# Staging the turned columns: four buffers of 512 KB in place of two of 1 MB

**Trace summary.** How to read it: one execution, slowest core, us unless ns; L and a number is a source line. 1 busy time by engine, 2 the same in 40 slices (tenths; PEclk the granted TensorE clock), 3 DMA queues, 4 the chain that set the end, 5 groups by cost and what they waited for, 6 DMA issues and landing times.

```text
span 1384.5 us, 17725 instructions
## 1 busy us (share of the span) xinstructions
PE 1225.8 (89%) x6014; PEld 966.9 (70%) x6014; DVE 1158.2 (84%) x1092; ACT 908.2 (66%) x1057; POOL 214.0 (15%) x270
## 2 busy tenths in 40 slices
PE   4686788989997999999995697979899999999997
PEld 4575677777885666666663575757678888888886
DVE  4476788888983999999999586868788888899997
ACT  3454555667774656566564576767787777777875
POOL 0000000000000000111111858485720000000000
PEclk8689999999998999999997898989999999999999
DMA  9999999978760636455456877877759999699993
GB/s 378 418 413 378 354 341 353 356 296 335 280 236 9 235 121 233 146 182 197 142 216 246 317 273 280 304 275 300 277 204 360 377 365 379 242 359 386 394 382 141
DMA packets 72244, 397.44 MB, mean 287 GB/s; under 512 B 6400, under 2 KB 19456, under 8 KB 50176
## 3 DMA queue, kind: packets, MB, share of 16 engines
q1 hardware_dynamic: 53952, 342.24, 65.1%
q10 hardware_dynamic: 14144, 46.14, 8.3%
q0 software_dynamic: 4096, 8.40, 1.8%
HBM read 325.45 MB, written 71.30 MB: 287 GB/s over the span
## 4 chain that ended last, share of the span: by engine, by line
PE 44%; DVE 6%; POOL 6%; issue 6%; ACT 3%; DMA 2%; ACTq 0%; DVEq 0%; POOLq 0%
PE ps L493 9%; PE ps L494 9%; PE ps L498 9%; POOL work L1239 6%; PE ps L599 3%; PE ps L601 3%; PE ps L600 3%; PE ps L602 3%; PE ps L583 3%; DMA work<-scaled_rows,near_idx 2%; DVE top_val L1038 2%; DVE top_idx L1041 2%; ACT work L871 1%; DVE low L979 1%; ACT high L736 1%
## 5 line engine op out<-in xcount | busy, mean ns | idle before, releaser
L979 DVE TENSOR_TENSOR low<-stream,high 128x1024 fp32r<-128x1024 f32 x384 | 455.6, 1219 | 44.9 <-ACT high L736 34.3
L736 ACT ACTIVATE high<-stream 128x1024 fp32r<-128x1024 f32 x384 | 400.3, 1057 | 99.3 <-PE ps L498 87.4
L493 PE MATMUL ps<-high,op_hi 128*128 128x512 f32 x768 | 308.9, 402 | 42.3 <-ACT high L736 42.0
L494 PE MATMUL ps<-high,op_lo 128*128 128x512 f32 x768 | 302.9, 394 | 0.0
L498 PE MATMUL ps<-low,op_hi 128*128 128x512 f32 x768 | 240.2, 394 | 15.3 <-DVE low L979 15.3
L493 PEld LDWEIGHTS ps<-high,op_hi 128*128 128x128 f32 x768 | 146.7, 191 | 75.0 <-ACT high L736 43.2
L803 ACT ACTIVATE stream<-ps 128x1536 f32<-128x1536 f32 (+1 forms) x96 | 125.7, 1311 | 110.7 <-PE ps L602 75.6
L467 PE MATMUL ps<-ident,stream 128*128 128x128 f32 x1024 | 148.0, 301 | 47.4 <-ACT work L712 38.7
L1239 POOL DMA_INDIRECT work<-scaled_rows,near_idx x128 | 172.6, 1349 | 88.0 <-issue 39.6
L498 PEld LDWEIGHTS ps<-low,op_hi 128*128 128x128 f32 x768 | 145.4, 190 | 49.2 <-DVE low L979 18.7
L467 PEld LDWEIGHTS ps<-ident,stream 128*128 128x128 f32 x1024 | 134.1, 157 | 63.0 <-ACT work L712 44.0
(11 more groups left out here) (114 smaller groups left out, 1421.6 us busy)
## 6 DMA issues: line engine op xcount, KB each, us to landing
stream<-adjT SPq DMA_DIRECT2D x104, 2048.0 KB, 7.7
stream<-in_adj SPq DMA_DIRECT2D x32, 2048.0 KB, 15.0
adjT<-work ACTq DMA_DIRECT2D x40, 1024.0 KB, 8.3
stream<-in_adj SPq DMA_DIRECT2D x24, 1024.0 KB, 5.8
adjT<-stream SPq DMA_DIRECT2D x24, 1024.0 KB, 6.6
stream<-adjT SPq DMA_DIRECT2D x4, 1024.0 KB, 7.0
xs<-in_x SPq DMA_DIRECT2D x8, 256.0 KB, 15.0
scaled_rows<-work ACTq DMA_DIRECT2D x4, 512.0 KB, 6.4
```

Source lines behind the costliest of these rows:

```text
L493: mm(bank(par), op_hi[op][:, cols], a_hi, start=s == 0 and m == 0, stop=False)
L494: mm(bank(par), op_lo[op][:, cols], a_hi, start=False, stop=False)
L736: act_fn(high[:, s % RING, :], stream[:, UNITS[k][s // SPU], (s % SPU) * SW:(s % SPU + 1) * SW], ACT.Copy).then_inc(high_made, 1)
L979: v.tensor_tensor(low[:, s % RING, :], stream[:, UNITS[k][s // SPU], (s % SPU) * SW:(s % SPU + 1) * SW], high_f[:, s % RING, :], ALU.subtr ...
```

**Old kernel.**

| | before |
|---|---|
| median of 3 runs | 1387.06 us (1379.95 to 1388.11) |
| profiled execution, its own time | 1386.26 us |
| span of the profiled execution | 1384.5 us |
| TensorE busy | 1225.8 us (89%) |
| VectorE busy | 1158.2 us (84%) |
| ScalarE busy | 908.2 us (66%) |
| HBM traffic over the span | 287 GB/s |
| ScalarE's copy to `work` (L712), x80 | 81.9 us busy, 98.3 us idle before it |
| stores `adjT<-work`, x40 | 1024 KB each, 8.3 us from issue to landing |

**Reference program.**

```python
def _lap_mul(A, x):
    d = 1.0 / jnp.sqrt(jnp.sum(A, axis=-1))
    return d[:, None] * (A @ (d[:, None] * x))

# layer 0
z = leaky_relu(_lap_mul(A, x) @ W1 + b1, 0.1)
sq = jnp.sum(z * z, axis=-1)
d2 = jnp.maximum(sq[:, None] + sq[None, :] - 2.0 * (z @ z.T), 0.0)
S = jnp.exp(-jnp.sqrt(d2 + 1e-10) / 2.0)
S = jnp.where(ranks < 4, S, 0.0)          # the 4 nearest rows of each row
x = layernorm(x + (_lap_mul(S + A, x) @ W2 + b2))
# layer 1
h = relu(A @ (x @ W1) + b1)
h = relu(A @ (h @ W2) + b2)
x = layernorm(x + h)
```

**Change tried.** The tile `work` (2 x 1 MB) is seen as four pieces of 512 KB. One sub (128x1024 fp32) fills a piece, and its store is issued right after its copy; before, two subs filled a half of `work` and one store carried both. A copy waits for the store of the sub four before it (before: the first sub of a group waited for the store of the group two before it). Four semaphores count the stores in place of two, and each reader of `adjT` or user of `work` waits for those that it needs.

```diff
-STORES = [(c, t) for c in range(NC) for t in range(NGRP) if (c, TURN_GROUPS[c][t]) not in LATER]
-STORED_BY = [[sum(cc <= c and w % 2 == i for w, (cc, _) in enumerate(STORES)) for i in range(2)] for c in range(NC)]
+STAGED = 4
+STORES = [(c, s) for c in range(NC) for s in range(SUBS) if (c, TURN_GROUPS[c][s // SPG]) not in LATER]
+STORED_BY = [[sum(cc <= c and w % STAGED == i for w, (cc, _) in enumerate(STORES)) for i in range(STAGED)] for c in range(NC)]
...
+        staged = work[:, :, :].rearrange("p b (h n) -> p (b h) n", h=2)
...
-                for i in range(2):
+                for i in range(STAGED):
                     sp.wait_ge(turned_stored[i], 16 * STORED_BY[c][i])
...
-                        w = STORE_NO[c, grp]
-                        if s % SPG == 0 and w >= 2:
+                        w = STORE_NO[c, s]
+                        if w >= STAGED:
 
-                            act.wait_ge(turned_stored[w % 2], 16 * (w // 2))
-                            cc, tt = STORES[w - 2]
-                            if SPG * tt in EARLY_AT[cc]:
-                                act.wait_ge(low_made, EARLY_AT[cc][SPG * tt + SPG - 1] + 1)
-                        buf = work[:, w % 2, s % SPG * SW:(s % SPG + 1) * SW]
+                            act.wait_ge(turned_stored[w % STAGED], 16 * (w // STAGED))
+                            cc, ss = STORES[w - STAGED]
+                            if ss in EARLY_AT[cc]:
+                                act.wait_ge(low_made, EARLY_AT[cc][ss] + 1)
+                        buf = staged[:, w % STAGED, :]
                         act.wait_ge(turned, n + 1)
                         act_fn(buf.rearrange("p (m i) -> p m i", m=SB), turned_now, ACT.Copy).then_inc(turned_out, 1)
                         act.wait_ge(turned_out, copied_before(n + 1))
-                        if s % SPG == SPG - 1:
-                            to = TURN_GROUPS[c][grp] * GW
-                            act.dma_start(adjT[c, :, to:to + GW], work[:, w % 2, :]).then_inc(turned_stored[w % 2], 16)
+                        to = TURN_SUBS[c][s] * SW
+                        act.dma_start(adjT[c, :, to:to + SW], buf).then_inc(turned_stored[w % STAGED], 16)
```

More of the change, by code:

```diff
@@ L239, in build @@
         turned_out = sem("turned_out")
-        turned_stored = [sem(f"turned_stored{i}") for i in range(2)]
+        turned_stored = [sem(f"turned_stored{i}") for i in range(STAGED)]
         unit_summed = sem("unit_summed")
@@ L759, in first_row @@
             def first_row(o, c):
-                act.wait_ge(turned_stored[0], 16 * STORED_BY[NC - 1][0])
+                for i in (0, 1):
+                    act.wait_ge(turned_stored[i], 16 * STORED_BY[NC - 1][i])
                 act.wait_ge(sq_ready, o + 1)
@@ L963, in _ @@
                         else:
-                            w = STORE_NO[c, grp]
-                            v.tensor_tensor(low[:, m % RING, :], work[:, w % 2, s % SPG * SW:(s % SPG + 1) * SW],
+                            v.tensor_tensor(low[:, m % RING, :], staged[:, STORE_NO[c, s] % STAGED, :],
                                             high_f[:, m % RING, :], ALU.subtract).then_inc(low_made, 1)
@@ L1011, in rest_of_row @@
                 else:
-                    dve.wait_ge(turned_stored[1], 16 * STORED_BY[NC - 1][1])
+                    for i in (2, 3):
+                        dve.wait_ge(turned_stored[i], 16 * STORED_BY[NC - 1][i])
                 v.tensor_copy(sq_col[:, c * RB:(c + 1) * RB], ps[:, 5, 0:RB])
```

**After the run.** The edit hardly moved the run time (-0.38%).

The changed kernel takes 1379.6 us (median of 19 runs, 1371.2 to 1386.79); the kernel before takes 1386.43 us over as many (1378.95 to 1391.42). The ratio is 0.9962, with a 95% interval of 0.9944 to 0.998: faster by 0.4%, or 5.3 us.

What follows compares the result with a forecast made beforehand. The DMA engines were taken to bound mostly the first half of the first stage. 5 us from idle DMA time plus 2 us at its end less 1 us for issues gave 6 us, from 1387 to 1381 us, range 1366 to 1392.

Steps and rivals of the forecast that it cites:

- 5 + 2 - 1: First stage: 5 us from idle DMA time, 2 us at its end, less 1 us for issues; 6 us gained.
- What bounds the stage: First half of the first stage: mostly the DMA engines, share 1.02 at 413 GB/s from 50 to 100 us.
- Where there is room: First stage, 150 to 300 us: DMA shares 0.89, 0.96, 0.88 leave 13.5 us, of which 5 us counted on.
- The same bytes must move whatever their grain.: First half of the first stage: no bytes saved; a shorter wait comes back elsewhere or at the loads.
- The issues: ScalarE's queue: 40 more issues of 0.34 us, 13.6 us in all, mostly in idle time; 1 us charged.
- The end of the stage: SyncE's first loads from adjT wait 11.6 us for stores; a half-size last store gives back about 2 us.
- The other side: First stage: half of the 13.6 us of issues lands late on the copy chain, DMA time unchanged; 1394 us.
- The later stages: After the first stage: they keep their work and their time.

Runs made afterwards that it cites:

- the split: Kernel before, with each 1 MB store cut into two of 512 KB, both issued after the second copy, waits by pair as before; 1406.78 us, ratio 1.0156.
- the sooner start alone: Changed kernel, but the first copy of a pair waits for both stores of the pair two before it; 1396.62 us, ratio 1.0081 to the kernel before.
- the sooner release alone: Changed kernel, but stores go in pairs after the second copy, each copy waiting for its own piece; 1399.76 us, ratio 1.0098 to the kernel before.

**Why the time came out where the prediction had it, and which steps did not hold.**

The time was forecast at 1381 us and came out at 1379.6, a gain of 5.3 us by the ratio (0.9962). The main cause is that the change is two large effects of opposite sign. With each store of 1 MB sent as two of 512 KB, one directly behind the other, and nothing else changed, the kernel is 21.6 us slower (1.0156). Letting each store start right after its copy and each copy wait for its own piece alone takes 26.9 us off that. The forecast had a small gain less a small cost, 5 + 2 - 1; against these two runs both terms were too small by about 20 us, and that its total holds is luck. Some of both sums may be one effect that cancels: the two issues in a row of the split hold ScalarE's queue for 37.9 us, and in the changed kernel, where they are parted, all 80 take 27.3 us. With a tiny store added behind each of the 40 large ones of the kernel before, issues held that queue for 22.1 us more and the kernel was 8.7 us slower; at that rate it is an estimated 4 us of each sum. No run isolated it.

- **What bounds the stage.** The forecast said that in the first half it is mostly the DMA engines and not the handshake between copy and store, since their share is 1.02 at 413 GB/s from 50 to 100 us. That held up to 100 us: 403 GB/s were moved before and 404 after, and the shorter wait came back at the loads, as forecast (they land in 16.8 us, 15.0 before). It failed from 100 to 150 us, where 376 GB/s became 414. For the stage as a whole the rotation of the buffers counts as well. With 80 stores of 512 KB that each start right after their copy, the kernel is 16.5 us faster when each copy waits for its own piece alone and not for those of a whole pair. With three pieces in place of four it is 1.7% slower than the changed one, and ScalarE's wait for stores grows from 38.9 to 70.8 us; TensorE's granted clock was lower there too (0.80 and 0.89 over the first 300 us), which may be part of that loss.

- **Where there is room.** The forecast took one minus the DMA share from 150 to 300 us, 13.5 us, and counted on 5. The lead was won elsewhere: SyncE issued its loads 6.8 us sooner by 163 us, by when the kernel before had issued 22 of its 40 stores, and gained less than 0.1 us more from there to the eighth chunk. From 100 to 150 us, which the forecast left out, the engines had a share of 0.98, yet moved 376 GB/s before and 414 after, 1.9 MB more; 10 us windows showed 335 and 347 GB/s that became 394 and 418. The share does not show that: in the second of these windows it read 1.00 at 347 GB/s.

- **"The same bytes must move whatever their grain."** True of the bytes, and the step that left a term out of the sum. The same 40 stores of 1 MB in 4 KB packets in place of 8 KB made the kernel 8.5 us slower (1.0061, 1.0037 to 1.0086). The total rate did not fall at first (391 and 392 GB/s in the first 50 us), but the stores landed in 9.4 us and not 8.3, and ScalarE waited for them 65.1 us and not 55.2. From 17 to 21 us, with two stores on their way beside the loads in both kernels, the stores' queue moved 1.02 MB before and 0.76 MB with short packets, and the loads' queue 0.56 and 0.84 MB, at the same ratio of packets, 0.84. The Trainium skill, on the page "DMA: Bandwidth & Descriptors", section "Queues, rings and completion order", says that each DMA engine takes turns between the queues that have work for it, a whole packet of several descriptors at a time. If that packet shrinks with the pieces it is made of, a queue whose pieces are halved gets less per turn beside one whose pieces stay; the bytes of these 4 us agree, and no run here shows how the profile's packets make up those that the engines take in turn.

- **The issues.** The forecast charged 1 us for 40 more issues of 0.34 us, taking ScalarE's idle time as a cushion. One tiny store behind each of the 40 cost 8.7 us (1.0063, 1.0042 to 1.0083), with landing times nearly as before. The second issue held the queue for 497 ns in the median, up to 1333, and 22.1 us in all, and it lies right before the next work of ScalarE, often the next copy, on which the turns wait. The Trainium skill, on the page "DMA: Bandwidth & Descriptors", section "Issuing engines are not separate DMA queues", calls the sequencer's time to start a DMA usually small relative to the DMA itself; half a microsecond is small beside a store of 8.5 us here too, but it stood on the path. In the changed kernel each issue follows one copy and takes 0.34 us in the median, 13.4 us more in all than before; at the rate of the tiny stores (8.7 us for 22.1) that would be an estimated 5 us, against the 1 us forecast. No run isolated it there.

- **The end of the stage.** 2 us were forecast from the wait of the first loads back from `adjT`. That wait fell by 1.0 us (11.6 to 10.6), and the lead grew from 6.9 us at the last chunk to 7.2 us at the first of those loads. By one execution of each kernel the term is small, about half of what was said.

- **The other side.** 1394 us was named as the slower end, if half of the issue time fell on the copies' chain. That issues on this chain cost time is shown: with a tiny store added behind each of the 40 the kernel took 1394.15 us. That the number agrees is partly chance, as those issues held the queue for 22.1 us and not the 13.6 us of the forecast. In the changed kernel this did not win because the sooner start and release paid more than was thought.

- **The later stages.** Forecast as unchanged. The lead is 7.2 us at the first load back and 7.6 us at the start of the second pass. The profiled executions then part by 7.5 us more in code that the change leaves alone; the medians of 19 runs are only 6.8 us apart in all.

How start and release work together is measured as a sum only: on top of the split stores, the sooner start alone gave 10.4 us, the sooner release alone 8.0 us, both together 26.9 us. Why the two together give more was not tested. How the 21.6 us of the split divide in the changed kernel itself stays open too.

**What to carry to other kernels.**

Cutting a staged store in two was worth it here only with the smaller piece both sent and freed by itself: with one of the two the kernel was 11 to 14 us slower than with the large stores, with both 5 us faster. Count what the cut itself costs before: one more issue in the chain of the engine that fills the buffers, and shorter packets, which here handed DMA time to the queue beside them. Where a DMA share near 1 speaks against any gain, compare the GB/s of narrow windows with the best window of the same stage: 376 beside 413 was room here, and the changed kernel moved 414.

**What the runs showed of the hardware that was not expected.**

- With a store's packets halved from 8 to 4 KB, its queue moved 0.76 MB and not 1.02 in the 4 us from 17 to 21 us, and the loads' queue 0.84 MB and not 0.56; both times 0.84 packets of the stores went for each packet of the loads. The 1 MB stores landed in 9.4 us and not 8.3.
- A DMA share of 1.00 went with 347 GB/s in one window of 10 us, and one of 1.02 with 424 GB/s in the next.
- A DMA issued directly behind another on ScalarE's queue held it for 447 to 1333 ns, median 497, though it moved only 1 KB; the one before it took 338 ns in the median. Two stores of 512 KB issued in a row took 0.82 us together, and 0.34 us each when they were parted by a copy.
